# A recommendation tower on one core: tiles written out, and the second correction's DMA moved within the chunk

**Profile.** One profiled execution on the slowest core, in us unless ns is written; L12 is line 12 of the kernel. 1 busy time (PEld: TensorE's weight loads), 2 busy tenths in 40 slices (PEclk: granted clock), 3 DMA queues, 4 the chain that ended last, 5 costly groups with the idle time before them and its releaser, 6 DMA issues.

```text
span 2237.2 us, 26822 instructions
## 1 busy us (share of the span) xinstructions
PE 2144.6 (96%) x8428; PEld 1437.1 (64%) x8428; DVE 1885.7 (84%) x1950; ACT 1587.1 (71%) x1816; POOL 1873.5 (84%) x1052
## 2 busy tenths in 40 slices
PE   0799999999999999999999999999999999999999
PEld 0466666666666666666666666666666666666665
DVE  1688889988888888988888888888889888898882
ACT  1677777777777777777777777776777777777663
POOL 7798888988898888988889888898888877777773
PEclk9899999999999999999999999999999999999999
DMA  3566776767666766667766677667766677666662
GB/s 78 140 151 164 168 160 147 159 162 175 151 145 150 179 160 151 147 159 168 164 144 150 162 166 171 138 151 169 177 142 152 150 167 172 141 152 140 146 140 57
DMA packets 113199, 339.40 MB, mean 152 GB/s; under 512 B 22641, under 2 KB 23409, under 8 KB 110130
## 3 DMA queue, kind: packets, MB, share of 16 engines
q0 software_dynamic: 47360, 226.53, 50.5%
q1 hardware_dynamic: 65714, 111.22, 15.5%
HBM read 11.56 MB, written 0.00 MB: 5 GB/s over the span
## 4 chain that ended last, share of the span: by engine, by line
PE 87%; DMA 8%; POOL 3%; issue 2%; ACT 1%; DVE 0%; POOLq 0%; SPq 0%
PE acc L416 18%; PE acc L424 18%; PE acc L417 18%; PE misc L407 17%; DMA minus<-sums 7%; PE ybank L402 5%; PE acc L482 4%; POOL emb L289 1%; PE misc L468 1%; PE misc L490 1%; PE misc L460 1%; PE ybank L382 1%; POOL low L313 1%; PE misc L382 0%; POOL emb L301 0%
## 5 line engine op out<-in xcount | busy, mean ns | idle before, releaser
L313 POOL TENSOR_TENSOR low<-raw,high 128x1024 fp32r<-128x1024 f32 (+1 forms) x512 | 1415.3, 2768 | 146.5 <-PE acc L424 108.4
L560 ACT CAST high<-raw 128x1024 fp32r<-128x1024 f32 (+1 forms) x512 | 565.2, 1151 | 311.1 <-DVE raw L644 305.4
L644 DVE TENSOR_TENSOR raw<-ybank,xr 128x1024 f32<-128x1024 f32 (+1 forms) x512 | 671.3, 1353 | 12.2 <-DMA xr<-xr 4.3
L416 PE MATMUL acc<-high,w2h 128*128 128x512 f32 x1152 | 516.5, 448 | 0.0
L644 DVE TENSOR_TENSOR sums<-ybank,xr 128x1536 f32<-128x1536 f32 x256 | 447.8, 1749 | 46.6 <-DMA minus<-sums 43.2
L407 PE MATMUL misc<-whole,w1t 128*128 128x512 f32 x1024 | 484.8, 596 | 0.0
L417 PE MATMUL acc<-high,w2l 128*128 128x512 f32 x1152 | 454.5, 395 | 0.0
L558 ACT ACTIVATE minus<-sums 128x1536 fp32r<-128x1536 f32 x256 | 381.5, 1490 | 3.6 <-PE acc L424 0.5
L648 DVE TENSOR_TENSOR whole<-ybank,bsb 128x512 f32<-128x512 f32 x512 | 328.8, 683 | 60.9 <-ACT bsb L578 56.8
L307 POOL DMA_DIRECT2D minus<-sums x256 | 282.1, 1102 | 113.0 <-PE acc L417 107.0
L424 PE MATMUL acc<-low,w2h 128*128 128x512 f32 x1152 | 355.4, 416 | 7.5 <-issue 7.5
(11 more groups left out here) (75 smaller groups left out, 1858.4 us busy)
## 6 DMA issues: line engine op xcount, KB each, us to landing
minus<-sums POOLq DMA_DIRECT2D x256, 768.0 KB, 6.8
xr<-xr SPq DMA_DIRECT2D x128, 224.0 KB
xr<-xr SPq DMA_DIRECT2D x128, 192.0 KB
xr<-xr SPq DMA_DIRECT2D x128, 160.0 KB, 2.5
emb<-neg POOLq DMA_DIRECT2D x16, 1024.0 KB, 6.7
xr<-xr SPq DMA_DIRECT2D x128, 96.0 KB, 2.4
xr<-xr SPq DMA_DIRECT2D x128, 64.0 KB
emb<-land SPq DMA_DIRECT2D x7, 1024.0 KB, 4.4
```

The costliest lines, as they stand in the source:

```text
L313: nc.gpsimd.tensor_tensor(rest_of(k), product_of(k), round_of(k).bitcast(F32), ALU.subtract)\
L416: nc.tensor.matmul(psum, weights[:, w, :], round_of(k)[:, i, :], start=first and i == 0, stop=False)
L560: nc.scalar.copy(round_of(k), product_of(k)).then_inc(s_round[k], 1)
L644: nc.vector.tensor_tensor(product_of(k), y, x, ALU.mult).then_inc(s_product[k], 1)
```

**Old kernel.**

| what | value |
|---|---|
| median of 3 runs | 2239.61 us (2239.58 to 2240.22) |
| the profiled execution | 2239.01 us, span 2237.2 us |
| TensorE matmul busy | 2144.6 us (96%) |
| VectorE busy | 1885.7 us (84%) |
| ScalarE busy | 1587.1 us (71%) |
| GpSimd busy | 1873.5 us (84%) |
| DMA moved | 339.40 MB, 152 GB/s on average |
| TensorE clock granted, mean | 0.996 of full speed |

**Task.**

```python
e = jnp.stack([tbl_0[ids[:, 0]], tbl_1[ids[:, 1]],
...
def _cin_layer(h, h0, W, b):
    Wr = W.reshape(W.shape[0], Hn, Mn)
    x = jnp.einsum('bhd,bmd,ohm->bod', h, h0, Wr) + b[None, :, None]
    return jax.nn.relu(x)
...
x1 = _cin_layer(h0, h0, W1, b1)
next_hidden = x1[:, :64]
direct1 = x1[:, 64:]
direct2 = _cin_layer(next_hidden, h0, W2, b2)
result = jnp.concatenate([direct1, direct2], axis=1)
z = jnp.sum(result, axis=-1)
h = jnp.concatenate([z, dense_ctx], axis=1)
h = jnp.maximum(h @ W_top1 + b_top1, 0.0)
h = jnp.maximum(h @ W_top2 + b_top2, 0.0)
y = h @ W_top3
```

**Patch.** The loops over tiles become Python loops, so that every tile's instructions are written out. The DMA of a negative is issued after group B's remainder instead of after Z's, and GpSimd waits for the negation before B. `SHARES` spreads the gathers of a tile more evenly; the share fetched before the first chunk goes from 17 gathers to 16. In the first tile, the second negation moves from before the first chunk's relu to behind chunk 0's B rounding on ScalarE, and its DMA moves into chunk 0.

```diff
-SHARES = (2, 2, 3, 2, 2, 2, 2, 0, 3, 1, 3, 1, 3, 2, 2, 2)
+SHARES = (2, 2, 2, 2, 2, 2, 2, 2, 2, 1, 2, 1, 3, 2, 3, 2)
...
                 rest_by_dma(c, A)
+                if now and g == ADD1_AT:
+                    pool.wait_ge(s_neg1, (t + 2) * 2)
+                if now and g == ADD2_AT:
+                    pool.wait_ge(s_neg2, (t + 2) * 2)
+                if c == 0:
+                    pool.wait_ge(s_neg2, 2)
                 rest_by_pool(c, B)
+                if now and g == ADD1_AT:
+                    add_negative(neg1, s_add1)
+                if now and g == ADD2_AT or c == 0:
+                    add_negative(neg2, s_add2)
...
                 rest_by_dma(c, E)
-                if now and g == ADD1_AT:
-                    pool.wait_ge(s_neg1, (t + 2) * 2)
-                if now and g == ADD2_AT:
-                    pool.wait_ge(s_neg2, (t + 2) * 2)
                 rest_by_pool(c, Z)
-                if now and g == ADD1_AT:
-                    add_negative(neg1, s_add1)
-                if now and g == ADD2_AT:
-                    add_negative(neg2, s_add2)
...
             add_negative(neg1, s_add1)
-            for f in range(8, 12):
-                gather(f)
-            pool.wait_ge(s_neg2, 2)
-            add_negative(neg2, s_add2)
-            for f in range(12, FIRST_SHARE):
+            for f in range(8, FIRST_SHARE):
                 gather(f)
...
-            with pe.Fori(1, TILES - 1) as t:
+            for t in range(1, TILES - 1):
                 for g in range(PER_TILE):
                     pe_iteration(pe, t * PER_TILE + g, g, t)
...
                 if isinstance(c, int) and c in (0, 1):
                     copy_parts(act, 0, ((0, 1),) if c == 0 else ((1, 1), (2, 1)))
+                    if c == 0:
+                        for half in range(2):
+                            negate(act, neg2, 0, s_neg2, s_add1, half)
                 copy_parts(act, t, PARTS_AT[g])
...
                 for half in range(2):
                     negate(act, neg1, 0, s_neg1, s_emb, half)
-                for half in range(2):
-                    negate(act, neg2, 0, s_neg2, s_add1, half)
```

More of the change, by code:

```diff
@@ L274, in _ @@
                     move(1)
-            with sp.Fori(1, TILES - 1) as t:
+            for t in range(1, TILES - 1):
                 for g in range(PER_TILE):
@@ L357, in _ @@
                 iteration(g, g, 0)
-            with pool.Fori(1, TILES - 2) as t:
+            for t in range(1, TILES - 2):
                 for g in range(PER_TILE):
@@ L362, in _ @@
                 iteration(CHUNKS - 2 * PER_TILE + g, g, TILES - 2, later=False)
-            with pool.Fori(CHUNKS - PER_TILE, CHUNKS) as c:
+            for c in range(CHUNKS - PER_TILE, CHUNKS):
                 iteration(c, None, None, now=False)
@@ L625, in _ @@
                 act_iteration(act, c, c, 0)
-            with act.Fori(1, TILES - 1) as t:
+            for t in range(1, TILES - 1):
                 for g in range(PER_TILE):
@@ L743, in _ @@
                 dve_iteration(dve, c, c, 0)
-            with dve.Fori(1, TILES - 1) as t:
+            for t in range(1, TILES - 1):
                 for g in range(PER_TILE):
```

**Predicted.** TensorE was taken as the bound, busy 2144.6 of 2237.2 us. Stops of about 31 us plus 3 at the head gave 34 us at most; with a few remainder waits staying, 2208 us, range 2202 to 2221.

**After the run.** Change in run time: -1.5%.

The changed kernel takes 2205.2 us (median, 2204.54 to 2205.55) against 2239.91 us before (the three times above and a fourth of 2245.02 us): a ratio of 0.9845, 95% interval 0.983 to 0.986. The profiled execution has a span of 2203.3 us against 2237.2, so 33.9 us less.

The account below looks back on a forecast made before the run.

Parts of the forecast that it names:

- the stops inside the tiles: TensorE's 19 stops: fourteen for a remainder DMA, five for nothing recorded; 23.3 us plus 8 at 0.4 each, about 31 us.
- the head: First tile: ScalarE's relu could start at 63.20 but waits behind the second negation until 66.02; 2.8 us on the path.
- The loop returns: TensorE's five waits for nothing recorded, 7.5 us, match the loop's five returns; written-out tiles remove them.
- The place of the negatives: Negative's DMA after B, half a chunk from where E's DMA, negative and next A followed each other; most remainder waits go.
- the fourteen waits: TensorE waiting for a remainder DMA, 15.8 us in total, twice in each of seven tiles that prepare a next one.
- a few remainder waits: Expected to stay on TensorE, since GpSimd's B now waits for the negation, 2.00 us of ScalarE work.
- The way to a slower kernel: GpSimd, late with X, Y and E, stops TensorE 4 us at fourteen places: 56 us, about 2262 us; slower 0.04.

**Why the prediction was right.**

The forecast was 2208 us, 2202 to 2221; 2205.2 us came. It named the stops that go, and they went; that the sum came out so well is partly luck. It added up 34 us at most, 31 for the stops inside the tiles (the returns among them) and 3 for the head. The span fell by 33.9: 26.1 us inside the tiles and 7.8 at the head. Two errors of 5 us cancelled.

The main cause of the gain is that TensorE's stops inside the tiles went. Between chunk 0 and the last chunks the steps of the chain exceeded the regular 16.38 us by 30.6 us in all before and by 4.5 us after. That is 26.1 of the 33.9 us by which the span fell; the head gave the other 7.8. The price of the stops was nearly right: 31 us against these 30.6. What was not foreseen is that 4.5 us stay.

**The loop returns.** The step said that the five waits for nothing recorded (7.5 us) are the returns of the hardware loop and go with it, about 9.5 us with what a step loses beyond its wait. Written-out tiles alone brought the kernel from 2238.42 to 2229.63 us, and by steps the returns cost 8.9 us. Right. The Trainium skill, Runtime: NRT & Kernel Launch, Instruction fetch mechanics, says that a taken branch whose target is not held makes the engine wait for a DMA fetch of it. The trace agrees: at the return into tile 2 TensorE stood for 1.7 us, to 601.15 us, without any releaser, and the DMA's two instruction queues moved four packets around it, at 598.52, 598.61, 600.97 and 602.20 us (queue, packets, MB, share of the stretch from 597 to 604 us):

```profile
q8 instruction: 2, 0.03, 1.6%
q14 instruction: 2, 0.02, 0.7%
```

Each of the five returns has four such packets within 4.0 us; with all tiles written out, no four lie within 5.7 us (counted from 100 us on).

**The place of the negatives.** The step said that the next A's remainder DMA was slow because the 1 MB negative stood directly before it, and that most of the fourteen waits go when the negative stands behind B. Right, and all fourteen went. With the negatives alone put back into their old place, the changed kernel took 2222.88 us and had fourteen remainder waits of 15.6 us again. So this part is worth 17.7 us in the changed kernel.

**What the prediction did not see: the two are not independent.** It added the parts. With the negatives moved alone and the loops kept, the kernel took 2241.69 us, no gain: the waits for remainders became waits of 16.0 us for the rotated copies. By the medians the four parts done alone (the loops 8.8 us less, the head 7.6 less, the place 3.3 more, the shares 12.7 more) add up to 0.4 us less, and the whole change to 34.7 less. With all loops put back into the changed kernel it took 2240.21 us, so the loops cost about 35 us beside the other parts, where they had cost about 9 in the kernel before. With loops back on GpSimd and SyncE alone it took 2205.85 us, with loops back on TensorE, ScalarE and VectorE alone 2237.8 us: it is the computing engines' loops. In the shortest execution of this last kernel, 20.9 us of it lay at the five returns. Why the rotated copies also came later in the two kernels with the negatives moved and all loops kept stays open.

**What remains.** The prediction expected a few remainder waits to stay because GpSimd's B waits for the negation. None stayed. What stayed inside the tiles is 2.9 us of four waits for the rotated copies: the negative now runs beside the rotation, whose DMA took 5.86 us in one such chunk and 2.40 in the chunk before it. The Trainium skill, DMA: Bandwidth & Descriptors, Queues, rings and completion order, says that a DMA engine takes turns between the queues it has work for; a slower rotation beside a negative on another queue agrees with that. It does not settle which are slow, for eleven of the fourteen negatives made no step longer by more than 0.2 us.

**The head was mis-sized.** The prediction gave it 2.8 us, the relu of the first chunk waiting behind the second negation; 7.8 us were won. The relu's wait was 2.8 us as said. Beside it, the way from the relu's end over the rotation to the next product took 3.66 us instead of 7.07, since the negative's DMA, issued at 66.30 us before, no longer ran beside the rotation: 3.4 us that the prediction left out. The last 1.6 us are luck: the step before the relu ended that much earlier, and from run to run it moves by over 2 us. With the head's change alone the kernel took 2230.87 us against 2238.42, and the same way took 3.65 us. The prediction read the wait of ScalarE there and did not ask which DMA delayed the next wait.

**The shares.** The prediction gave them no price. With the old shares alone put back, the changed kernel took 2211.17 us: 2.3 us by the spans, 6 by the medians. In the kernel before, the new shares alone made it slower, 2251.12 us, since the waits at the five returns rose from 7.5 to 18.7 us.

**The way to a slower kernel.** It was GpSimd late behind its new wait, 56 us at the fourteen places. It didn't happen: after the change TensorE has no wait for a remainder of GpSimd's. What the moved negative did cost, with the loops kept, was the wait for the rotated copies, which was not among the ways named.

**What to carry to other kernels.**

A hardware loop's return is not a fixed price: it was 1.6 to 2.0 us by steps in one arrangement and 3.3 to 6.5 us in others, and tuning done beside the loop (here the uneven gathers) can be tuning for the loop. A bulk DMA in front of a deadline DMA on the same queue shows as a long transfer right behind its issue; find the gap in the chunk for it, and then look at what it meets on the other queue. Parts of a change that each gain nothing alone may gain together, so undo parts from the end as well as adding them from the start.

**What the hardware showed that was not expected.**

- The same five loop returns cost TensorE 7.5 us of waits with one set of gathers per chunk and 18.7 us with another, which differs in five of the sixteen counts. Behind a loop's branch the first instruction packet came after 2.3 to 2.5 us with the one, where the DMA engines were busy for 0.81 to 0.83 of that time, and after 3.6 us with the other, where they were full.
- A stop of 4.7 us was followed by stretches with a granted clock of 0.84 and 0.82, so its step grew by 6.5 us; a stop of 1.7 us left the clock at 1.00 and cost 1.9 us. In the kernel with all loops back, the stretch behind a stop of 3.4 us had 0.50, and that step grew by 6.3 us.
- Loops on the two engines that issue the DMAs were free: 2205.85 us against 2205.2.
- The kernels with the negative moved and the computing engines looped varied by 15 to 21 us from run to run (the widest from 2229.68 to 2250.87), the changed kernel by 1 us. The longer executions have the lower mean granted clock (0.991 at 2250.87 us, 0.998 at 2231.9).
